# First attention, odd tiles: scores as one product of whole 32-bit numbers instead of three products of rounded parts

## The edit

For odd tiles, the scores of a head become one product of whole 32-bit queries and keys over 256 columns, as the even tiles have it over 128. The keys are kept whole for all 16 tiles (`kT`), and the rounded keys, their rests, the rounded queries and their rests are gone. ScalarE copies the transposed queries of odd tiles, VectorE those of even tiles, into two buffers. The scores of a step now also wait until the scores of the step before have been read (`masked`).

```diff
-    kT = sb(attn, "kT", [P, B, P])
-    kTh = sb(attn, "kTh", [P, NT, P], F32R)
-    kTl = sb(attn, "kTl", [P, NT, P], F32R)
+    kT = sb(attn, "kT", [P, NT, P])
...
-    qT = sb(work, "qT", [P, HC, P])
-    qTh = sb(work, "qTh", [P, HC, P], F32R)
-    qTl = sb(work, "qTl", [P, HC, P], F32R)
+    qT = [sb(work, f"qT{i}", [P, HC, P]) for i in range(2)]
...  TensorE, scores
-            pe.wait_ge(sem("qT"), i + 1)
+            pe.wait_ge(sem(f"qT{i % 2}"), i // 2 + 1)
+            if i:
+                pe.wait_ge(sem("masked"), i)
             bank = PS[:, SB_:SB_ + 2, :].rearrange("p a (h n) -> p (a h) n", h=2)
-            kh, kl = (k[:, 2 * b:2 * b + 2, :].rearrange("p a n -> p (a n)") for k in (kTh, kTl))
+            keys = kT[:, 2 * b:2 * b + j + 1, :].rearrange("p a n -> p (a n)")
             for h in range(HC):
-                if j:
-                    pe.matmul(bank[:, h, 0:nk], qTh[:, h, :], kh, start=True, stop=False)
-                    pe.matmul(bank[:, h, 0:nk], qTh[:, h, :], kl, start=False, stop=False)
-                    m = pe.matmul(bank[:, h, 0:nk], qTl[:, h, :], kh, start=False, stop=True)
-                else:
-                    m = pe.matmul(bank[:, h, 0:nk], qT[:, h, :], kT[:, b, :], start=True, stop=True)
+                m = pe.matmul(bank[:, h, 0:nk], qT[i % 2][:, h, :], keys, start=True, stop=True)
             m.then_inc(sem("scores"), 1)
...  ScalarE, index stage
-            if t % 2 == 0:
-                act.activation(kT[:, t // 2, :], PS[:, LB, P:2 * P], ACT.Copy)
-            act.activation(kTh[:, t, :], PS[:, LB, P:2 * P], ACT.Copy).then_inc(sem("kTh"), 1)
+            act.activation(kT[:, t, :], PS[:, LB, P:2 * P], ACT.Copy).then_inc(sem("kT"), 1)
...  ScalarE, attention
-            act.activation(qTh[:], PS[:, QTB, :].rearrange("p (h n) -> p h n", h=HC), ACT.Copy).then_inc(sem("qTh"), 1)
+            act.activation(qT[1][:], PS[:, QTB, :].rearrange("p (h n) -> p h n", h=HC), ACT.Copy).then_inc(sem("qT1"), 1)
...  VectorE, index stage
-            dve.wait_ge(sem("kTh"), t + 1)
+            dve.wait_ge(sem("kT"), t + 1)
...
-            dve.tensor_tensor(kTl[:, t, :], bank[:, P:2 * P], kTh[:, t, :].bitcast(F32), ALU.subtract)
...  VectorE, attention
-            if i % 2:
-                dve.wait_ge(sem("qTh"), i // 2 + 1)
-                dve.tensor_tensor(qTl[:], bank, qTh[:].bitcast(F32), ALU.subtract).then_inc(sem("qT"), 1)
-            else:
+            if i % 2 == 0:
                 dve.wait_ge(sem("qtrans"), i + 1)
-                dve.tensor_copy(qT[:], bank).then_inc(sem("qT"), 1)
+                dve.tensor_copy(qT[0][:], bank).then_inc(sem("qT0"), 1)
```

## The program it belongs to

```python
q = (q_lat @ q_b_w).reshape(b, s, H, QKD).transpose(0, 2, 1, 3)
...
scores = (jnp.einsum('bhqd,bhkd->bhqk', q_nope, k_nope) + jnp.einsum('bhqd,bhkd->bhqk', q_pe, k_pe)) * QKD ** (-0.5)
...
mask = topk_mask & causal
scores = jnp.where(mask[:, None], scores, -jnp.inf)
attn = jax.nn.softmax(scores, axis=-1)
out = jnp.einsum('bhqk,bhkd->bqhd', attn, v).reshape(b, s, H * VD)
return out @ o_w
```

## Where the time went without the edit

| | before |
|---|---|
| median of 3 runs | 1957.17 us (1953.29 to 1958.75) |
| profiled execution: its own time, its span | 1961.35 us, 1960.0 us |
| TensorE matmul (PE) busy | 1807.4 us, 92% |
| weight load (PEld) busy | 1348.2 us, 69% |
| VectorE (DVE) busy | 1318.8 us, 67% |
| ScalarE (ACT) busy | 928.7 us, 47% |
| GpSimd (POOL) busy | 484.6 us, 25% |
| granted TensorE clock, mean | 0.965 of full |
| chain that ended last, TensorE's share | 63% |

### One profiled run, no edit

How to read it: one execution, slowest core, us unless ns; L and a number is a source line. 1 busy time by engine, 2 the same in 40 slices (tenths; PEclk the granted TensorE clock), 3 DMA queues, 4 the chain that set the end, 5 groups by cost and what they waited for, 6 DMA issues and landing times.

```text
span 1960.0 us, 28410 instructions
## 1 busy us (share of the span) xinstructions
PE 1807.4 (92%) x9920; PEld 1348.2 (69%) x9920; DVE 1318.8 (67%) x3749; ACT 928.7 (47%) x2384; POOL 484.6 (25%) x435
## 2 busy tenths in 40 slices
PE   8989877999999999999997889999958999999986
PEld 7878766787878787888885566777745555555442
DVE  2887877666666666666687988687846656565642
ACT  2222324556656666666564655455413444434431
POOL 0000002333333333343343322020120212221222
PEclk9999989999999999999998999899978999999988
DMA  5000012101010101010000430000022222112200
GB/s 193 13 22 12 12 39 92 44 1 44 1 44 1 44 1 44 1 63 1 1 1 24 110 107 1 1 1 1 1 72 60 56 60 52 33 45 60 56 13 16
DMA packets 47569, 70.65 MB, mean 36 GB/s; under 512 B 7681, under 2 KB 28194, under 8 KB 47428
## 3 DMA queue, kind: packets, MB, share of 16 engines
q1 hardware_dynamic: 47428, 68.84, 12.2%
HBM read 45.19 MB, written 4.23 MB: 25 GB/s over the span
## 4 chain that ended last, share of the span: by engine, by line
PE 63%; DVE 14%; issue 3%; ACT 3%; POOL 1%; DMA 1%; SPq 0%; DVEq 0%; POOLq 0%; ACTq 0%
PE PS L422 4%; PE PS L411 4%; PE PS L692 3%; PE PS L399 3%; PE PS L713 3%; PE PS L617 3%; PE PS L722 3%; PE PS L437 3%; PE PS L681 3%; PE PS L439 3%; PE PS L438 3%; PE PS L660 3%; PE PS L383 2%; PE PS L503 2%; PE PS L504 2%
## 5 line engine op out<-in xcount | busy, mean ns | idle before, releaser
L1583 POOL TENSOR_TENSOR prob<-prob,rsum 128x512 f32<-128x512 f32 (+1 forms) x128 | 190.5, 1488 | 413.5 <-DVE rsum L1253 413.5
L869 ACT ACTIVATE prob<-prob,nmax 128x128 f32<-128x128 f32 (+1 forms) x512 | 225.2, 444 | 0.2 <-DVE nmax L1247 0.2
L1475 DVE TENSOR_REDUCE gmax<-PS 128x2 f32<-128x512 f32 x256 | 164.5, 683 | 75.7 <-PE PS L660 75.7
L1557 POOL TENSOR_TENSOR rstd<-stat,minus_half 128x1 f32<-128x1 f32 x64 | 36.1, 564 | 652.8 <-DVE stat L1130 652.8
L1034 ACT ACTIVATE gp<-PS 128x512 f32<-128x512 f32 x256 | 138.7, 595 | 122.4 <-PE PS L681 122.1
L1247 DVE CUSTOM_DVE_ANT_0 prob<-PS,mask 128x128 f32<-128x128 f32 (+1 forms) x512 | 151.9, 353 | 46.3 <-PE PS L397 44.5
L503 PE MATMUL PS<-x1h,ints 128*128 128x512 f32 x352 | 152.2, 432 | 26.7 <-DVE x1l L1316 9.8
L855 ACT ACTIVATE qtok<-PS 128x256 f32<-128x256 f32 x128 | 49.4, 386 | 206.3 <-DVE r L1225 206.3
L504 PE MATMUL PS<-x1l,ints 128*128 128x512 f32 x352 | 143.4, 407 | 0.0
L876 ACT ACTIVATE pT<-PS 128x512 f32<-128x512 f32 (+1 forms) x128 | 104.0, 813 | 75.5 <-PE PS L411 73.8
L287 PE MATMUL PS<-XT,wq_i 128*128 128x128 f32 x1024 | 120.8, 278 | 0.0
(11 more groups left out here) (195 smaller groups left out, 4488.8 us busy)
## 6 DMA issues: line engine op xcount, KB each, us to landing
wt_o<-in_o_w SPq DMA_DIRECT2D x8, 1024.0 KB, 8.3
qs<-qhi SPq DMA_DIRECT2D x64, 128.0 KB, 2.4
packed<-in_qpack SPq DMA_DIRECT2D x33, 128.0 KB, 2.1
packed<-zeros SPq DMA_DIRECT2D x33, 128.0 KB, 3.0
XT<-in_xT SPq DMA_DIRECT2D x8, 512.0 KB, 3.6
wq_i<-in_wq_i SPq DMA_DIRECT2D x4, 1024.0 KB, 10.9
wt_qn<-in_qnT SPq DMA_DIRECT2D x8, 512.0 KB, 3.7
X<-in_x SPq DMA_DIRECT2D x4, 1024.0 KB, 9.5
```

Of the source, the lines that this page charges most:

```text
L869: ins = act.activation(p, p, ACT.Exp, bias=nmax[i % 3][:, h:h + 1], scale=-1.0, accum_out=psum_[i % 3][:, h:h + 1])
L1475: dve.tensor_reduce(gmax[t % 2][:, :, p2, g], PS[:, GS + a_, :].rearrange("p (h n) -> p h n", h=2), AX.X, ALU.max, negate=True).then_inc(s ...
L1583: pool.tensor_tensor(p, p, rsum[i % 3][:].unsqueeze(2).broadcast_to([P, HC, nk]), ALU.mult).then_inc(sem("prob"), 1)
```

## Timing with the edit

Slower: a run takes 0.59% more time than it did.

| | before | after |
|---|---|---|
| median | 1956.39 us (1953.29 to 1958.75, 4 runs) | 1967.37 us (1965.14 to 1971.13, 4 runs) |
| ratio, with its 95% interval | | 1.0059 (1.0037 to 1.0081) |
| profiled execution: time, span | 1961.35, 1960.0 us | 1966.12, 1964.8 us |

What follows compares the result with a forecast made beforehand. The prediction took TensorE to set the pace where the change acts: 1957 + 19 for the whole products - 7 for the missing splits = 1969, with 1 us for the extra wait 1970 us, range 1961 to 1980.

Steps and rivals of the forecast that it cites:

- The term of +19 us: Odd tiles' scores in attention: four whole products take 1.73 us where twelve rounded took 1.43; about 0.30 us in 64 steps.
- The rival: Odd tiles' scores: whole products at 0.12 us a record save 30 us, splits 7, giving 1920 us; chance of faster 0.06.
- forecast 13 us: Whole kernel: the predicted slowdown, from 1957 us to 1970 us.
- The other side: Time given back by the missing splits: 5 us in the index stage and 2 us of other waits, less 1 us for the extra wait.
- The index term: Index stage, TensorE's waits for the latents' last part: splits gone save at most 4.5 + 2.2 us, counted as 5 us.
- the wait: New wait before the scores in attention: long met when TensorE arrives, its issue may cost a little, counted as 1 us.

## Looking back

### Why the prediction was right, and where its terms were off

The main cause of the slowdown is that a whole 32-bit product of 256 columns takes TensorE 0.43 us, and the three rounded products that it replaces take 0.36 us together. On the chain of waits the four heads of an odd tile hold TensorE for 1.73 us instead of 1.43 us, with no gap on either side, and over the 64 odd steps the medians are 1.73 and 1.42 us. With only the products replaced, and everything else as before, the kernel took 1975.71 us beside a median of 1958.72 us for before (ratio 1.0096, 1.0076 to 1.0116, so 18.8 us more, or 17.0 by the medians). With three rounded products in place of the whole one, and everything else as changed, it took 1950.93 us beside the same 1958.72 (ratio 0.9957, 0.9943 to 0.9970, so 8.4 us less, or 7.8 by the medians). The change, at 1967.37 us against 1956.39, is the sum of the two within their intervals.

1. *TensorE sets the pace in attention, so a price on TensorE is a price of the whole.* Right. The term of +19 us (64 times 0.30) measured 18.8 us in time with the splits (15 to 23 by the interval) and 20.0 us without them, and 20.7 and 19.8 us in the length of attention with and without the splits. With one rounded product in place of the whole one, the scores of an odd step took 1.26 us less (0.47 for 1.73) and attention became 71.6 us shorter, of 80 us for 64 steps; 6.5 us of the rest were new waits for GpSimd's division of the probabilities.
2. *The price of a whole product can be read from another line of the same kernel with the same shape.* Right. The indexer's scores, 128x128 weights against 256 columns of 32-bit numbers, took 1.73 us for four, and the new scores took 1.73 us for four. A whole product stands as two records of about 0.217 us each, a rounded one as one record of 0.119 us. The three rounded products had left out the product of the two low parts. The Trainium skill, in "FP8 and Floating Point Precision", section "TensorE Precision Notes", says that true FP32 takes 4 passes through the array (high and low parts, each with each). The trace comes near that, since 0.433 us is 3.6 times 0.119 us.
3. *The rival: 0.12 us a record, as weight loads would pace them, for a gain.* It falls. That pace stands in the trace for whole products of 128 columns (eight records in 0.99 us); with 256 columns eight took 1.73 us.
4. *The missing splits of the keys give back 5 us in the index stage.* Right in its mechanism, too large. TensorE's waits for the latents' last part fell from 17.3 us in 13 waits to 14.3 us in 7, and with those splits put back in the changed kernel they were 17.7 us in 13: 3.0 to 3.4 us. The term counted whole durations (0.28 us for a subtraction, 0.27 us for a copy). On one engine such operations followed each other closer than that: before, VectorE's operations ahead of and behind the subtraction started 0.50 us apart (121.19 and 121.69), after, 0.30 us (134.33 and 134.63), so taking the subtraction out gave 0.20 us.
5. *The missing splits of the queries give back 2 us of waits.* Right: TensorE's waits for the queries of odd tiles fell from 4.7 us before to 0.7 us after, and those of even tiles from 3.4 to 2.5 us, while its waits for GpSimd's division rose from 0.6 to 2.0 us. Attention is 2.1 us shorter without the splits where the products are rounded (774.8 for 776.9) and 3.0 us where they are whole (794.6 for 797.6), each from one trace. All missing splits together took VectorE's load down by 40 us over the span, and most of that was off the path.
6. *The added wait costs about 1 us.* It cost nothing that can be seen: in an odd step of the changed kernel the scores begin at 612.23 us, where the product ahead of them ends, and TensorE's waits ahead of the scores, over the whole run, are 2.5 us for VectorE's copy of the queries and 0.7 us for ScalarE's, with none for the reading of the step before.

Of the forecast 13 us the main term, 19 us, stood in both measurements (18.8 us with the splits, from the ratio 1.0096; 20.0 us without, from 0.9957 to 1.0059). The other side gave back more than forecast: 7.2 us (from the ratio 1.0096 to 1.0059) to 8.4 us (0.9957) for the missing splits and the new wait together, where 7 less 1 had been forecast, and that is where 11.0 us came out for 13. The index term does not explain it, since a smaller one moves the sum away from 11.0. The traces place 3.0 to 3.4 us in the index stage and 2.1 to 3.0 us in attention; what makes up the remaining 1 to 3 us was not shown, and it is within the intervals. That the sum came this close owes something to luck, as the index term and the wait, both counted too high, have opposite signs.

### What to carry to other kernels

Don't count products on TensorE by their number: here one whole product in place of three rounded ones was 0.075 us dearer at 256 columns. Read the price from start to start, from a line of the same trace that has the same type and the same number of columns; at 128 columns a record of a whole product took 0.12 us, at 256 it took 0.22 us. Splitting numbers into rounded parts costs other engines work, and as long as those engines stand off the path most of that work is free: here 40 us of VectorE's work, with the copies and the new wait, came to 7 to 8 us of time. When an operation leaves a chain on one engine, count the distance between its neighbours' starts and not its duration.

### What was unexpected of the hardware

Two profiled executions of unchanged code differed by as much as the smaller effects here. Attention started at 287.9 us in one and at 284.5 us in another with the same index stage, and the unchanged part from the feed-forward to the end took 895.2 us in the profile of before, 888.6 us in that of after, and 891.2 to 891.7 us in the four experiments. The granted clock of TensorE goes with it: from the feed-forward to the end its mean was 0.95 in the profile of after and 0.94 in the other five, and the same matmuls kept TensorE busy for 791.4 us in after, 797.6 to 798.2 us in the experiments and 800.2 us in before. One place shows the price. In the kernel before, two like groups of eight products of the latents came after like waits of 2.46 us (timeline of TensorE):

```profile
205.31 2.42 PE L312 MATMUL PS<-a1w,XT 128*128 128x320 f32 x8 [2.46 <-DVE q1s L1179]
...
237.35 4.11 PE L312 MATMUL PS<-a1w,XT 128*128 128x320 f32 x8 [2.46 <-DVE q1s L1179]
```

The stretches (us, then busy time of TensorE, weight load, VectorE, ScalarE and GpSimd, the granted clock, and the DMA's share and GB/s) show 1.00 (2.4 GHz) for the first and 0.64 for the second, a mean over a fall that the two shorter stretches below show:

```profile
205.00:208.00 3.00, 2.69 (x10) 2.01 (x11) 2.76 (x8) 0.23 (x2) 0.00 (x0) 1.00 0.00 0
237.00:240.00 3.00, 2.65 (x6) 1.78 (x7) 2.75 (x8) 0.00 (x0) 0.00 (x0) 0.64 0.00 0
...
237.00:237.50 0.50, 0.15 (x1) 0.15 (x2) 0.46 (x2) 0.00 (x0) 0.00 (x0) 1.00 0.00 0
...
238.50:239.50 1.00, 1.00 (x3) 0.61 (x3) 0.96 (x3) 0.00 (x0) 0.00 (x0) 0.50 0.00 0
```

The granted clock fell to 0.50 (1.2 GHz) while the second group ran, though TensorE had stood idle for 2.46 us ahead of either group. The same work after the same wait took 1.7 us longer where the clock fell. That all of the spread comes from this was not shown.
